# Text encoder: the products over 96 and 97 rows contract over 128, with zero rows added to the weights

## The diff under test

`x` gets all 128 partitions, with rows 96 to 127 set to one; the weights of `qkv`, `project`, `up` and the gate and the bias tile `add` get 128 rows, those past 96 (or past the bias row) zero, stored so in HBM by the host's layout. `project` reads the columns out of all 128 rows of `sq`, whose last 32 are cleared first. The products name all 128 rows. The load of the q, k, v weights is one transfer in place of two.

```diff
-        self.x = sb("x", [Q + 1, C, N])
+        self.x = sb("x", [128, C, N])
...
-        self.wqkv = sb("txt_wqkv", [Q + 1, 2, C, 3 * D])
-        self.wo = sb("txt_wo", [Q, 2, C, D])
-        self.w1 = sb("txt_w1", [Q, 2, C, FF])
+        self.wqkv = sb("txt_wqkv", [128, 2, C, 3 * D])
+        self.wo = sb("txt_wo", [128, 2, C, D])
+        self.w1 = sb("txt_w1", [128, 2, C, FF])
...
-        self.add = sb("txt_add", [Q + 1, 4, D])
+        self.add = sb("txt_add", [128, 4, D])
...
-        self.wg = sb("txt_wg", [Q, C, D])
+        self.wg = sb("txt_wg", [128, C, D])
...
-                        sp.dma_start(v.wqkv[0:Q, l, :, :], m.d["txt_wqkv"][o:o + Q, :, :]).then_inc(sem, 16)
-                        sp.dma_start(v.wqkv[Q:Q + 1, l, :, :], m.d["txt_wqkv"][o + Q:o + Q + 1, :, :])\
-                            .then_inc(sem, 16)
+                        sp.dma_start(v.wqkv[:, l, :, :], m.d["txt_wqkv"][l * 128:(l + 1) * 128, :, :]).then_inc(sem, 16)
...
-                                    k = Q + 1 if c == 0 else Q
-                                    last = nc.tensor.matmul(ps[0:WT, bank + half, 0:288], x[0:k, c, a:a + WT],
-                                                            v.wqkv[0:k, i // 3, c, half * 288:(half + 1) * 288],
+                                    last = nc.tensor.matmul(ps[0:WT, bank + half, 0:288], x[:, c, a:a + WT],
+                                                            v.wqkv[:, i // 3, c, half * 288:(half + 1) * 288],
...
-                            nc.tensor.matmul(y, x[0:Q + 1, 0, a:a + WT], v.add[0:Q + 1, 2 * (i // 3) + which, :],
+                            nc.tensor.matmul(y, x[:, 0, a:a + WT], v.add[:, 2 * (i // 3) + which, :],
                                              start=True, stop=False)
-                            nc.tensor.matmul(y[:, Q:D], x[0:Q, 1, a:a + WT], m.ident(Q), start=False, stop=False)
+                            nc.tensor.matmul(y[:, Q:D], x[:, 1, a:a + WT], m.konst[:, 0:Q], start=False, stop=False)
...
-                        rows_out(i, 0, [cols[:, c, 0:GT] for c in range(C)], v.wo[:, i // 3, :, :], s_proj, s_n1)
+                        rows_out(i, 0, [m.sq_all[:, c, 0:GT] for c in range(C)], v.wo[:, i // 3, :, :], s_proj, s_n1)
...
-                                                        x[0:Q, c, at(i):at(i) + GT], start=c == 0, stop=c == C - 1)
+                                                        x[:, c, at(i):at(i) + GT], start=c == 0, stop=c == C - 1)
...
-                                                        x[0:Q, k, at(i):at(i) + GT], start=k == 0, stop=k == C - 1)
+                                                        x[:, k, at(i):at(i) + GT], start=k == 0, stop=k == C - 1)
...
-                    nc.vector.memset(x[Q:Q + 1, 0, :], 1.0).then_inc(s_ones, 1)
+                    nc.vector.memset(x[Q:128, :, :], 1.0)
+                    nc.vector.memset(m.sq_all[Q:128, :, 0:GT], 0.0).then_inc(s_ones, 1)
```

More of the change, by code:

```diff
@@ L508, in qkv_weights @@
                     def qkv_weights(l, sem):
-                        o = l * (Q + 1)
-                        sp.dma_start(v.wqkv[0:Q, l, :, :], m.d["txt_wqkv"][o:o + Q, :, :]).then_inc(sem, 16)
-                        sp.dma_start(v.wqkv[Q:Q + 1, l, :, :], m.d["txt_wqkv"][o + Q:o + Q + 1, :, :])\
-                            .then_inc(sem, 16)
+                        sp.dma_start(v.wqkv[:, l, :, :], m.d["txt_wqkv"][l * 128:(l + 1) * 128, :, :]).then_inc(sem, 16)
                     def other_weights(l, sem):
-                        sp.dma_start(v.wo[:, l, :, :], m.d["txt_wo"][l * Q:(l + 1) * Q, :, :]).then_inc(sem, 16)
-                        sp.dma_start(v.w1[:, l, :, :], m.d["txt_w1"][l * Q:(l + 1) * Q, :, :]).then_inc(sem, 16)
+                        sp.dma_start(v.wo[:, l, :, :], m.d["txt_wo"][l * 128:(l + 1) * 128, :, :]).then_inc(sem, 16)
+                        sp.dma_start(v.w1[:, l, :, :], m.d["txt_w1"][l * 128:(l + 1) * 128, :, :]).then_inc(sem, 16)
                         sp.dma_start(v.w2[:, l, :, :], m.d["txt_w2"][l * 128:(l + 1) * 128, :, :]).then_inc(sem, 16)
@@ L531, in _ @@
                         sp.dma_start(v.b1[:, l, :], m.d["txt_b1"][l * 128:(l + 1) * 128, :]).then_inc(s_vec, 16)
+                    sp.wait_ge(s_set, 1)
                     sp.dma_start(v.add[Q:Q + 1, :, :], m.d["txt_add"]).then_inc(s_wm, 16)
@@ L548, in _ @@
                     pool.memset(zeros[:, :], 0.0).then_inc(s_zero, 1)
-                    pool.memset(v.add[0:Q, :, :], 0.0).then_inc(s_set, 1)
+                    pool.memset(v.add[:, :, :], 0.0).then_inc(s_set, 1)
                     pool.memset(v.gx[:, :, :, :], 0.0).then_inc(s_set, 1)
@@ L693, in _ @@
                     pe.wait_ge(s_x0, C)
-                    pe.wait_ge(s_wa, 32)
+                    pe.wait_ge(s_wa, 16)
                     pe.wait_ge(s_ones, 1)
@@ L732, in _ @@
                             if i == 0:
-                                pe.wait_ge(s_wl, 80)
+                                pe.wait_ge(s_wl, 64)
                             qkv(i + 3, range(3))
@@ L2574, in layout @@
                                        "b1", "W2", "b2", "ln2_g", "ln2_b")}
-    wqkv = np.zeros((2, Q + 1, C, 3 * D), np.float32)
+    deep = lambda w: np.concatenate([w, np.zeros((128 - Q,) + w.shape[1:], np.float32)], 0)
+    wqkv = np.zeros((2, 128, C, 3 * D), np.float32)
     for l in range(2):
@@ L2578, in layout @@
         wqkv[l, Q, 0] = np.concatenate([t["bq"][l], t["bk"][l], t["bv"][l]])
-    a["txt_wqkv"] = wqkv.reshape(2 * (Q + 1), C, 3 * D)
+    a["txt_wqkv"] = wqkv.reshape(2 * 128, C, 3 * D)
     a["txt_add"] = np.stack([t["bo"], t["b2"]], 1).reshape(1, 4, D)
     both = lambda f: np.concatenate([f(0), f(1)], 0)
-    a["txt_wo"] = both(lambda l: rows(t["Wo"][l], Q))
-    a["txt_w1"] = both(lambda l: rows(t["W1"][l], Q))
+    a["txt_wo"] = both(lambda l: deep(rows(t["Wo"][l], Q)))
+    a["txt_w1"] = both(lambda l: deep(rows(t["W1"][l], Q)))
     a["txt_w2"] = both(lambda l: rows(t["W2"][l], 128))
@@ L2586, in layout @@
     a["txt_b1"] = both(lambda l: t["b1"][l].reshape(FC, 128).T)
-    a["txt_wg"] = rows(i["L0_txt_Wg"], Q)
+    a["txt_wg"] = deep(rows(i["L0_txt_Wg"], Q))
     wqk = np.zeros((2, D, HEADS, HPAD), np.float32)
@@ L2594, in layout @@
     bqk[1, :, DH] = 1.0
-    deep = lambda w: np.concatenate([w, np.zeros((128 - Q,) + w.shape[1:], np.float32)], 0)
     a["a0_wqk"] = deep(wqk.reshape(2, C, Q, HEADS * HPAD).transpose(2, 0, 1, 3))
```

## The computation

```python
x = _ln(word_emb[tri] + pos_emb3[None] + type_emb[0][None, None], emb_ln_g, emb_ln_b)
for i in range(2):
    q, k, v = (x @ W[i] + b[i] for W, b in ((Wq, bq), (Wk, bk), (Wv, bv)))
    ...                       # softmax over the 3 rows of a triple, 12 heads: c
    x = _ln(x + c @ Wo[i] + bo[i], ln1_g[i], ln1_b[i])
    f = gelu(x @ W1[i] + b1[i])
    x = _ln(x + f @ W2[i] + b2[i], ln2_g[i], ln2_b[i])
x = x * sigmoid(x @ Wg + bg) * mask[..., None]
hs = own row + neighbours' rows of the next and previous triple
return _ln(hs + aux, norm_g, norm_b)
```

## The kernel as it stood

| what | value |
|---|---|
| time of the profiled execution | 998.76 us |
| its span | 997.0 us |
| TensorE busy over the span | 815.3 us (82%) |
| weight loads (PEld) | 591.8 us (59%) |
| VectorE busy | 427.5 us (43%) |
| mean granted clock of TensorE | 0.883 |
| TensorE's last product of the text stage | starts at 231.76 us |
| granted clock, 50 to 75 us | 0.71 (TensorE busy 15.17 of 25 us) |
| granted clock, 100 to 200 us, each 25 us | 1.00 (TensorE busy 22.69 to 23.16 of 25 us) |
| granted clock, 215 to 220 and 220 to 225 us | 0.50 (TensorE busy 5.00 of 5 us) |

### Its profile

How to read it: one execution, slowest core, us unless ns; L and a number is a source line. 1 busy time by engine, 2 the same in 40 slices (tenths; PEclk the granted TensorE clock), 3 DMA queues, 4 the chain that set the end, 5 groups by cost and what they waited for, 6 DMA issues and landing times. The chain is left out here.

```text
span 997.0 us, 13408 instructions
## 1 busy us (share of the span) xinstructions
PE 815.3 (82%) x5050; PEld 591.8 (59%) x5050; DVE 427.5 (43%) x1039; ACT 308.8 (31%) x610; POOL 241.4 (24%) x222
## 2 busy tenths in 40 slices
PE   3768999987858999988898399999826987937996
PEld 2547777766533444433643288888715665736995
DVE  6843665212343545450499322233213334662332
ACT  1334444531112545442332011111013344412331
POOL 5377200010000000000022506546311012252442
PEclk9978999976866999995789599999958998958999
DMA  4994000000100000000125717754163200127672
GB/s 104 275 281 107 13 1 1 1 1 23 48 0 1 1 1 1 1 2 0 52 70 223 284 61 266 235 178 119 13 183 112 83 11 11 25 46 226 226 224 75
DMA packets 48115, 89.33 MB, mean 90 GB/s; under 512 B 8805, under 2 KB 36893, under 8 KB 46004
## 3 DMA queue, kind: packets, MB, share of 16 engines
q1 hardware_dynamic: 36212, 76.16, 23.5%
q0 software_dynamic: 10384, 11.30, 5.0%
q10 hardware_dynamic: 1456, 1.02, 0.4%
HBM read 65.36 MB, written 23.07 MB: 89 GB/s over the span
## 5 line engine op out<-in xcount | busy, mean ns | idle before, releaser
L1248 DVE TENSOR_REDUCE a_neg<-ps 111x2 f32<-111x666 f32 x72 | 61.4, 853 | 76.4 <-PE ps L1150 76.4
L1188 ACT ACTIVATE a_p<-ps 111x666 int32<-111x666 f32 x72 | 52.2, 726 | 81.2 <-PE ps L1162 81.2
L1150 PE MATMUL ps<-a_k,a_q 32*111 32x333 f32 x288 | 61.9, 507 | 11.3 <-DVE a_neg L1248 11.1
L1162 PE MATMUL ps<-a_q,a_k 32*111 32x333 f32 x288 | 63.1, 516 | 2.4 <-ACT a_p L1188 2.0
L1616 ACT ACTIVATE ex_silu<-ps 128x501 f32<-128x501 f32 x32 | 18.8, 589 | 149.0 <-PE ps L1571 149.0
L1563 PE MATMUL ps<-ex_xa,ex_w 128*128 128x167 f32 x384 | 59.6, 312 | 2.1 <-DVE ex_hidden L1635 1.5
L1563 PEld LDWEIGHTS ps<-ex_xa,ex_w 128*128 128x128 f32 x384 | 56.6, 194 | 4.5 <-DVE ex_xb L1628 2.4
L1417 POOL MEMSET y_rows<- 111x2304 f32 x1 | 2.0, 2017 | 207.0 <-POOLq L133 207.0
L1635 DVE TENSOR_TENSOR ex_hidden<-ex_silu,ps 128x501 f32<-128x501 f32 x32 | 21.6, 677 | 71.1 <-ACT ex_silu L1616 69.7
L1080 PE MATMUL ps<-cen,a_wqk 128*128 128x333 f32 x96 | 44.3, 553 | 7.9 <-DVE cen L1224 7.9
L2245 ACT ACTIVATE h<-ps,l_bw 128x128 f32<-128x128 f32 x108 | 29.8, 375 | 66.4 <-PE ps L2134 66.4
(11 more groups left out here) (331 smaller groups left out, 1742.0 us busy)
## 6 DMA issues: line engine op xcount, KB each, us to landing
ex_w<-in_e_gu SPq DMA_DIRECT2D x16, 1152.0 KB, 10.9
slot_x<-txt_zeros SPq DMA_DIRECT2D x5, 2470.0 KB, 26.6
l_bw<-in_e_w SPq DMA_DIRECT2D x18, 675.0 KB, 4.1
ex_w<-in_e_d SPq DMA_DIRECT2D x16, 576.0 KB, 8.4
l_we<-in_e_w SPq DMA_DIRECT2D x8, 576.0 KB, 7.7
l_bx<-slot_x SPq DMA_DIRECT2D x18, 130.0 KB
txt_w<-in_txt_w SPq DMA_DIRECT2D x4, 576.0 KB
y_rows<-y_rows SPq DMA_DIRECT2D x2, 999.0 KB
```

The source lines that it names most:

```text
L1150: last = nc.tensor.matmul(ps[0:RT, FRONT + i, 0:SEQ], q[r, n % 4, t * RT:(t + 1) * RT], k[r, n % 4, :], start=True, stop=True)
L1162: last = nc.tensor.matmul(ps[0:RT, WEIGH + i, 0:SEQ], k[r, n % 4, t * RT:(t + 1) * RT], q[r, n % 4, :], start=True, stop=True)
L1188: nc.scalar.activation(p[:, n % 2, t, 2 * pair:2 * pair + 2, :], ps[0:RT, WEIGH:WEIGH + 2, 0:SEQ], ACT.Relu, bias=127.0 * MANT, scale=LOG2 ...
L1248: nc.vector.tensor_reduce(neg[:, n % 2, t, 2 * pair:2 * pair + 2, DH], ps[0:RT, FRONT:FRONT + 2, 0:SEQ], AX.X, ALU.max, negate=True).then_ ...
```

## Expected

The prediction took TensorE to set the pace in the text stage, busy over nine tenths of 100 to 200 us. From 998 us it took 8 for the clock and added 2 for longer memsets: 992 us, range 984 to 1001.

## Timing with the edit

Change in run time: -0.68%.

The kernel after took 992.12 us (median of 11 runs, 989.55 to 998.22), the one before 999.25 us in as many runs: a ratio of 0.9932, 95% interval 0.9908 to 0.9956. The profiled execution after spans 990.1 us, the one before 997.0 us.

What follows compares the result with a forecast made beforehand.

Steps and rivals of the forecast that it cites:

- a gain of 8 us by the clock: Text stage: if fuller products bring TensorE's clock back sooner, at most 13 us can be had; about 8 us counted.
- At full clock the change removes nothing.: Text stage: TensorE's products go at the rate of their moving columns, 250 ns each; more rows add no columns.
- About 5 us: Four sums after the last gate, about 2.5 us each at clock 0.50: at most about 5 us, most of it counted.
- After each wait TensorE begins at half the pitch.: Text stage: first 16 q, k, v products took 7.39 us against 4.0 later, first 16 of `up` 7.04 against 4.37.
- Half: Share counted of at most 3.4, 2.7 and 2.2 us at first q, k, v products, first `up` products, last gate.
- Some 2 us later: Start on VectorE: memset of 1.17 us becomes about 2.3, a further one adds about 0.5 and a gap, delaying the stage.
- The third more bytes of weights: Weight loads: a third more bytes load behind work that doesn't wait for them; no time counted.

## Afterwards

### Why the prediction was right

It forecast 992 us: off a time of 998, a gain of 8 us by the clock and a loss of 2 us at the start. Measured were 992.12 us against 999.25 before, a ratio of 0.9932. The mechanism held; that the sum fell on 992 itself is luck in part, as is told under "Where the rest came from".

**The main cause.** The last gate of the text stage contracts over 128 rows in place of 96, and with that TensorE's granted clock returns from 0.50 to 1.00 during the gate. The four sums behind it, unchanged themselves, take 5.27 us in place of 10.24; they take 5.27 with the gate alone deepened and 10.24 with everything but the gate deepened. With the gate alone deepened the kernel took 991.68 us, and with everything but the gate deepened 998.19 us, the kernel before taking 997.25 us beside them. With the sums deepened in place of the gate the clock came back inside the first sum, and the time was 993.54 us.

**"At full clock the change removes nothing."** Right: 24 products of q, k and v took 5.99 us over 128 rows and 6.00 over 97; 16 of the first feed-forward product 4.36 and 4.37. The weight loads didn't grow either: the median load of the gate's weights was 163 ns over 128 rows, and 163 ns over 96 with the gate put back. The Trainium skill states in "TensorE: Matmul & The Clock Gate", section "LDWEIGHTS (loading the stationary operand)", that a load is timed by its columns, not by its contracted rows. These two numbers agree.

**"About 5 us" from the sums, though they aren't deepened themselves.** Right: 10.24 less 5.27 is 4.97 us. Here the trace before had the sign to read: TensorE busy 5.00 of 5 us, stretch after stretch, at a clock of 0.50. Where the clock came back by itself, in the first q, k, v products and the first feed-forward products, its loss was at most 3.4 and 2.7 us; behind the gate it didn't come back, and the loss lasted as long as the work. The same page of the Trainium skill, in "Why this matters for your kernels", advises keeping TensorE busy to reach the full clock. This trace differs: before, TensorE worked from the gate's start at 214.67 us to the end of the sums at 229.18, and the clock did not rise.

**"After each wait TensorE begins at half the pitch."** Too broad: before, the second group's gate stood behind a wait of 1.07 us and took 2.34 us, all at full clock. The stretches that the sum counts did begin at half the pitch.

**"Half" of the other three stretches.** This is the term that was mis-sized. It put half of 3.4 us for the first q, k and v products, half of 2.7 for the first feed-forward products and half of 2.2 for the gate, 4.15 us together. Measured were 0.73 (7.39 to 6.66), 0.32 (7.04 to 6.72) and 0.64 (4.48 to 3.84): 1.7 us. In the first two the clock came back by itself with 96 or 97 rows. So fewer than 128 rows don't keep it down everywhere: the stationary operand had 104 and 128 columns there and 96 in the gate, and no run separates rows from columns. How soon differs from run to run: the first 16 q, k and v products took 6.39 to 7.39 us in four profiles with 97 rows, and 6.12 and 6.66 in two with 128, so the 0.73 can't be put down to the rows. For the first feed-forward products the four profiles with 96 rows lie between 6.88 and 7.05, the two with 128 at 6.45 and 6.72; a gain of some 0.4 us, if so few bear it.

**"Some 2 us later" by the longer memsets.** Right at the start, and less further on. After, the first product began at 16.55 us in place of 14.59, 1.96 later. VectorE's instruction behind these memsets began 2.04 us later (4.38 for 2.34): 1.76 are the longer memset (ones, into `x`), the further one (zeros, into `sq`) and the gap between them, and 0.28 is that the first memset itself began later (1.37 us against 1.09), which the forecast didn't have and whose cause stays open. With the memsets alone lengthened it was 1.95 at the start, of which 1.14 were left at the last gate: 0.39 went because the first products ran a little shorter in that run (7.00 us for 7.39), the rest before the first feed-forward products, which began 1.13 later (60.03 us for 58.90).

**The third more bytes of weights.** Right that nothing waits for them: up to the end of the text stage no wait of TensorE in the profile after ended with a load.

**Where the rest came from.** In microseconds later (+) or earlier (-) than before, by starts on TensorE: the first product +1.96, the first feed-forward products +1.12, the last gate +0.46, the first sum -0.13, the end of the sums -5.10, the last transposes of the text stage -5.20. Up to the end of the sums that is the terms above (1.96 - 0.73 - 0.32 - 0.64 - 4.97 = -4.70) and 0.4 us won in between. The remaining step to the span's -6.9 is none that the prediction named. Just behind the text stage, in the image tokens' stage, a wait for a bias load was 0.61 us long and not 2.42, and the products behind it took 6.20 us and not 5.38; by the following norm the lead was 6.35 us. The rows, before and then after:

```profile
240.67 5.38 PE L364 MATMUL ps<-tok_w,tok_t 96*16 96x64 f32 x64 [2.42 <-DMA tok_bl<-in_tok_bl]
...
233.50 6.20 PE L364 MATMUL ps<-tok_w,tok_t 96*16 96x64 f32 x64 [0.61 <-DMA tok_bl<-in_tok_bl]
```

Those products' time lay between 3.75 and 6.27 us in the six profiles. So 1.7 us of the 6.9 came behind the text stage, and no run ties them to the change: from the start of the last transposes to the end the profile before took 765.2 us, the one after 763.5 and the one with the gate alone deepened 765.7, and all six lie between 763.5 and 767.1. The errors of the sum offset each other: the half was 2.5 us too much (4.15 for 1.69), what it left for the sums, 3.85 of the 8 us, was 1.1 too little, and 0.4 in between and 1.7 behind the stage were not in it. It also set out from 998 us, the median of three runs, where eleven gave 999.25; the gain was 7.1 us and not 6.

**What the change could have left out.** The gate alone deepened (991.68 us) is not told apart from the whole change (992.12 us) by the times. The other products' rows and the second memset bought nothing that can be measured.

### What to carry to other kernels

Look for stretches in which TensorE is busy throughout and its granted clock is still at the low level: products there that contract over fewer than 128 rows can be filled up with zero rows. This cost no time of TensorE here (2.34 us for eight at full clock, over 96 rows and over 128), and it brought the full clock back for the four sums behind. It has to be tried, since products of 96 and 97 rows brought the clock back elsewhere in this kernel. Where the clock already returns, or never fell, deeper products won next to nothing (some 0.4 us in the first feed-forward products). One product group at the head of such a stretch was enough here. The clearing of the further rows belongs where no engine waits for it: with the sums deepened, whose rows GpSimd clears, the first product began at 14.59 us as before, and with the longer memsets on VectorE at 16.54.

### What the runs showed of the hardware

- TensorE stayed at 0.50 while it was busy without a pause for 14.5 us (214.67 to 229.18) with products of 96 rows on 96 and 78 columns and of 78 on 78, and the same sums ran at 1.00 throughout once a gate of 128 rows had brought the clock up. Busy time alone doesn't tell the clock.
- Rows alone don't tell it either. The clock came back during products of 96 rows on 128 columns (the first feed-forward products, 0.59 from 60 to 65 us and 1.00 behind) and, after, during the image tokens' products of 96 rows on 16 columns (0.50 from 230 to 235 us, 0.63 from 235 to 240). What sets these apart from the gate of 96 rows on 96 columns no run shows.
- The further rows need carry no data: with zero in both operands (the sums deepened alone) the clock rose as it did with ones against zero weights (the gate).
- Going from 96 rows to 128 cost nothing in a product's or a weight load's own time: 8 gate products took 2.34 us at full clock either way, and the median load of the gate's weights 163 ns.
